# Second attention of a two-layer model: another order of rows on VectorE and ScalarE

**Profiler page.** One profiled execution on the slowest core, in us unless ns is written; L12 is line 12 of the kernel. 1 busy time (PEld: TensorE's weight loads), 2 busy tenths in 40 slices (PEclk: granted clock), 3 DMA queues, 4 the chain that ended last, 5 costly groups with the idle time before them and its releaser, 6 DMA issues. The chain is left out here.

```text
span 1249.3 us, 24378 instructions
## 1 busy us (share of the span) xinstructions
PE 1007.7 (81%) x9153; PEld 595.4 (48%) x9153; DVE 815.4 (65%) x1845; ACT 551.8 (44%) x1023; POOL 574.7 (46%) x652
## 2 busy tenths in 40 slices
PE   3767789999999999999999994888898999544320
PEld 2333444444444444444444433777777778443220
DVE  4455567776877777676456642889799889457022
ACT  1124445555455554555554432565665664210210
POOL 4535546557646575444544444532232320026346
PEclk9998789999999999999999995699999998755675
DMA  4785554446353543523512212423223321131332
GB/s 127 189 174 103 116 115 113 103 112 150 70 133 100 123 127 80 127 69 80 187 45 102 75 62 70 156 86 105 72 86 104 86 76 49 32 107 40 97 95 77
DMA packets 90052, 125.52 MB, mean 100 GB/s; under 512 B 10634, under 2 KB 58688, under 8 KB 86224
## 3 DMA queue, kind: packets, MB, share of 16 engines
q1 hardware_dynamic: 69072, 86.50, 27.7%
q10 hardware_dynamic: 18816, 34.09, 9.1%
q0 software_dynamic: 2048, 3.37, 0.9%
HBM read 92.10 MB, written 32.25 MB: 100 GB/s over the span
## 5 line engine op out<-in xcount | busy, mean ns | idle before, releaser
L542 POOL TENSOR_TENSOR a_gw<-a_half,a_wb 128x512 f32<-128x512 f32 x128 | 163.0, 1273 | 244.0 <-ACT a_half L629 207.9
L1002 DVE TENSOR_REDUCE a_nmax<-ps 128x2 f32<-128x512 f32 (+1 forms) x192 | 131.0, 686 | 66.0 <-PE ps L724 65.9
L584 ACT ACTIVATE a_pr<-ps 128x512 f32<-128x512 f32 x192 | 114.4, 598 | 125.5 <-PE ps L713 123.1
L848 PE MATMUL ps<-a_e_hT,e_wg 128*128 128x512 f32 x272 | 146.0, 618 | 0.7 <-ACT a_th L631 0.7
L1149 DVE SCALAR_TENSOR_TENSOR a_up<-a_th,ps 128x512 f32<-128x512 f32 x136 | 92.9, 683 | 80.9 <-PE ps L861 78.7
L870 PE MATMUL ps<-a_hm,e_wd 128*128 128x512 f32 x272 | 143.5, 609 | 0.6 <-DVE a_hm L1161 0.6
L861 PE MATMUL ps<-a_e_hT,e_wu 128*128 128x512 f32 x272 | 143.9, 611 | 0.0
L629 ACT ACTIVATE a_half<-ps 128x512 f32<-128x512 f32 x136 | 81.0, 596 | 104.9 <-PE ps L848 104.9
L1161 DVE TENSOR_TENSOR a_hm<-a_up,a_gw 128x512 f32<-128x512 f32 x128 | 112.0, 875 | 1.9 <-POOL a_gw L542 0.6
L1709 POOL TENSOR_TENSOR a_prod<-a_q,a_kp 128x768 f32<-128x768 f32 (+1 forms) x32 | 53.5, 1694 | 111.1 <-PE ps L1917 107.6
L680 PE MATMUL ps<-a_mask,identb 128*128 128x256 bf16 (+1 forms) x192 | 64.6, 337 | 28.1 <-DVE a_nmax L1002 10.2
(11 more groups left out here) (266 smaller groups left out, 2056.0 us busy)
## 6 DMA issues: line engine op xcount, KB each, us to landing
a_wb<-e_wT_d ACTq DMA_DIRECT2D x128, 256.0 KB, 3.2
a_gw<-a_gd_d SPq DMA_DIRECT2D x16, 1024.0 KB, 4.8
a_qs<-a_terms_d SPq DMA_DIRECT2D x32, 384.0 KB, 5.5
a_ks<-a_terms_d SPq DMA_DIRECT2D x32, 384.0 KB, 6.6
a_gd_d<-a_gc SPq DMA_DIRECT2D x64, 132.0 KB, 2.5
a_terms_d<-a_parts SPq DMA_DIRECT2D x32, 192.0 KB, 2.2
a_terms_d<-a_parts SPq DMA_DIRECT2D x32, 128.0 KB, 2.6
a_terms_d<-a_parts SPq DMA_DIRECT2D x32, 64.0 KB, 2.5
```

Source lines behind the costliest of these rows:

```text
L542: nc.gpsimd.tensor_tensor(gw[:, par], half[:, par], wb[:, (u - 1) % RING], ALU.mult).then_inc(weighted, 1)
L584: nc.scalar.activation(dst, src, ACT.Exp).then_inc(exp_done, 1)
L848: nc.tensor.matmul(ps[:, G_BANK, :], wg[:, u, :], e_hT[:, c.k % 2, :], start=True, stop=True).then_inc(gates_full, 1)
L1002: nc.vector.tensor_reduce(dst, src, AX_X, ALU.max, negate=True).then_inc(m_read, 1)
```

**Starting point.**

| what | before |
|---|---|
| median of three runs | 1253.83 us |
| the profiled execution: its own time | 1251.07 us |
| its span | 1249.3 us |
| TensorE (PE) busy | 1007.7 us, 81% |
| VectorE (DVE) busy | 815.4 us, 65% |
| ScalarE (ACT) busy | 551.8 us, 44% |
| GpSimd (POOL) busy | 574.7 us, 46% |
| near_logits, line 1989, 32 instructions | 59.2 us, 1892 ns each |
| rstd, line 1699, 16 instructions | 30.7 us, 1920 ns each |

**Task.**

```python
h = _layernorm(x) * (1 + ca) + sa
# _L1_attn_ref, on h:
q, k, v = split(h @ qkv_w.T + qkv_b)            # 16 heads of 8
qs = einsum('bhnd,od->bhno', q, scale_embed)
for i, o in enumerate(OFFSETS):
    lg = (q . shift(k, o)) * inv * (1 + qs[..., i]) + pos_bias[i]   # NEG where n < o
p = softmax(logits)
out = sum_i p[..., i] * shift(v, o_i) * if_gain
gate = sigmoid(h @ gate_w.T + gate_b)
x = x + ga * ((out * gate) @ out_w.T + out_b)
```

**Patch.** VectorE's list of steps begins with `gated` in place of `add_bias`, and `moments` comes ahead of `maxima`. On ScalarE `modulate` moves ahead of the second `take_p`, and the affine half of the gate becomes a step of its own, `gate_factors`, behind the exponentials. The instructions themselves are the same.

```diff
             def gate(b):
                 act.wait_ge(t_full, b.x * 3 + 1)
                 nc.scalar.activation(th[:], ps[:, 4, 0:L], ACT.Tanh, bias=hbg[:], scale=0.5).then_inc(th_done, 1)
+
+            def gate_factors(b):
                 act.wait_ge(th_done, b.x + 1)
                 nc.scalar.activation(gs[:], th[:], ACT.Identity, bias=ifg[:], scale=ifg[:]).then_inc(gs_done, 1)
...
-            run(act, [("T", take_p(0)), ("T", take_p(1)), ("A", modulate), ("T", take_p(2)), ("T", take_p(3)),
+            run(act, [("T", take_p(0)), ("A", modulate), ("T", take_p(1)), ("T", take_p(2)), ("T", take_p(3)),
                       ("A", queries_keys), ("A", factors), ("T", gate), ("D", projected), ("X", exps),
-                      ("X", values)])
+                      ("T", gate_factors), ("X", values)])
...
-            run(v, [("X", add_bias), ("D", gated), ("L", statistics), ("X", maxima), ("L", moments), ("X", shift),
+            run(v, [("D", gated), ("X", add_bias), ("L", statistics), ("L", moments), ("X", maxima), ("X", shift),
                     ("L", normalise), ("T", divide), ("T", weighted), ("D", residual), ("S", near_logits),
                     ("S", far_logits)])
```

**Forecast.** TensorE and VectorE were taken to pace each other in the second attention: at most 1.1 us from TensorE's loop, 1.5 us by VectorE's floor. Taking 0.9 us of 16 passes, about 14 us, gave 1240 us, range 1230 to 1253 us.

**Outcome.** The edit hardly moved the run time (-0.46%).

The changed kernel took 1251.0 us as the median of 20 runs (1240.47 to 1263.07); the kernel before took 1254.78 us in 20 runs of its own. The ratio is 0.9954, with a 95% interval of 0.9933 to 0.9975. It is formed from fast runs alone, without one slow run of the changed kernel (1263.07 us), and is not the ratio of the two medians, which lie 3.8 us apart. The ratio means 0.46% or 5.8 us of 1254.78 us (3.1 to 8.4 us by the interval): faster, but 5.8 us is less than half of the 14 us that were forecast.

A forecast was written before the change was run, and what follows sets the result against it.

The forecast's parts named there:

- The direction: Whole kernel: faster by over 1% at 0.52, within 1% at 0.38, slower by over 1% at 0.10.
- the wait that had to go: Second attention: TensorE idles after its transposes until VectorE writes the gated output; 1.1 us a pass, removed by gated first.
- 0.9 us in each of 16 passes: Second attention: combined gain of both VectorE moves, not additive, taken as 0.9 us of 16 passes, about 14 us.
- The step on the gated output's new wait: VectorE, done at 927.08, waits for gather until 928.15 where add_bias filled the time; TensorE should close most of it.
- The step on rstd: Moments ahead of maxima gives GpSimd 2.4 us more, removing VectorE's wait for rstd, 0.9 us a pass.
- The floor: Second attention: VectorE's own work allows no pass below about 16.8 us, so its floor allows a gain of 1.5 us.
- No instruction was added: Whole change: it reorders steps and adds no instruction.
- ScalarE's affine step: ScalarE's moved affine half of the gate is off the path, since it has until the next pass.
- The strongest way to the other side: TensorE doesn't get ahead; VectorE loses 1.1 us or more ahead of gated, saves only 0.9; about 1270 us.

**Why the prediction was wrong.**

The direction and the wait that had to go were right; the sum over 16 passes was not, and two smaller steps missed.

**What made the gain.** The main cause is that VectorE now writes the gated output before it adds the biases, so TensorE no longer waits for it ahead of `turn_tokens`, the transposes of the next normalised batch. That wait came to 10.8 us in ten passes before and to none after, and the eleven passes from the fifth `turn_tokens` to the 16th, called steady here, fell from 205.24 to 194.88 us. But a gain in the whole time takes both of VectorE's moves. With the gated output first and the moments put back behind the maxima, the median pass at a full clock (a granted clock of 1.00, the upper of the two levels) was still 17.34 us, against 18.48 us before and 17.07 us with both moves, but the kernel took 1254.25 us, ratio 1.0014. With the moments early and the biases put back ahead of the gated output, the pass was 19.03 us and the time 1260.35 us, ratio 1.0062. Both moves together gave 0.9954.

**The step that failed: 0.9 us in each of 16 passes.** The forecast took 0.9 us a pass, multiplied it by all 16 batches, which gave 14 us, and put the first and the last passes at no loss. In the profiled execution the steady passes gave 0.94 us each, just about that, but only eleven passes are steady. Ahead of them, while the pipeline fills, the kernel took 58.17 us instead of 56.72, and behind them, while it drains, 61.08 instead of 59.08. So 10.4 us less 3.4 us remain, 6.9 us, and the measured ratio says 5.8 us.

The drain's loss comes from the change: it is there although the granted clock was 0.92 against 0.88 before, and with the old order in the last passes alone the drain took 59.69 us. The filling's loss is for the most part the clock of that execution. TensorE's last steps there, from its head sums to the fifth `turn_tokens`, took 9.76 us at a granted clock of 0.65, against 8.75 us at 0.80 before; in the kernel with half of the subtraction of the maxima left out, the same steps took 6.62 us at 1.00. Even without the filling's 1.45 us the sum is 8.4 us and not 14 us.

**The step on the gated output's new wait.** The forecast saw that it would now wait for TensorE's gather where the biases used to fill the time, and expected TensorE to close most of that gap. It did not: VectorE waits there 25.1 us in 13 of 16 passes, against 8.4 us in 2 before. In the steady passes this costs nothing that the runs show, because TensorE paces them: with half of the subtraction of the maxima left out, VectorE had 12.07 us less to do in the eleven passes and they still took 195.83 us. Where the pipeline drains, the wait is on the path, since everything behind it on VectorE, and then TensorE's head sums, windows and gather, follow in turn.

**The step on rstd.** The forecast counted the vanishing wait for rstd, 0.9 us a pass (7.8 us over ten passes, so rather 0.8), as a gain that adds little to TensorE's. The wait did vanish, but the move was worth more than was thought: the kernel without it lost the whole gain, 0.60% or 7.5 us, uncertain by about 3.6 us. The trace accounts for 0.27 us a pass at a full clock, because the wait lies between the gated output and the normalised attention output that TensorE's head sums wait for (11.08 us with the wait, 10.57 us without). That is 3.0 us in the eleven steady passes; where the rest comes from stays open.

**The floor.** The forecast held that VectorE's own work allows no pass under 16.8 us, from a stretch of 20 us in which the engine was busy for 18.39. Over the eleven passes VectorE was busy for 16.60 us a pass before and for 16.19 us after, and two full-clock passes of the changed kernel took 16.37 and 16.77 us. The floor was too high, but no term of the sum depended on it.

**What held.** No instruction was added, and ScalarE's affine step is off the path: with it put back the ratio was 0.9956. The strongest way to the other side, that TensorE doesn't get ahead and the kernel takes 1270 us, did not come about.

**What the clock took.** At a full clock the median pass fell from 18.48 to 17.07 us, by 1.4 us, while the mean over all eleven passes fell by 0.94 us. Part of this is one pass: the median passes over one of 19.33 us at a full clock, in which TensorE stood idle for 1.57 us ahead of its transposes and waited for nothing that the profile shows. The mean of the full-clock passes fell by 1.0 us, from 18.34 to 17.29. In the changed kernel four passes, counted from one gated output to the next, had a granted clock of 0.82 to 0.91 and took 18.09 to 19.50 us; before there were three, at 0.91 and 0.92, of 18.85 to 20.66 us. So a lower clock goes with a longer pass in both kernels, and one trace is a matter of luck: three more kernels with the same order on VectorE took 195.20, 198.79 and 203.92 us for the eleven passes, at clocks of 0.97, 0.95 and 0.92. That the steady passes gave just the 0.9 us of the forecast is luck in part, and so is it that 6.9 us come so near to the 5.8 us of the ratio. Whether the change itself lowers the clock can't be told: the mean over the runs was 0.892 after it, and 0.896 and 0.892 in two sets of runs of the kernel before.

**What to carry to other kernels.**

A step that stands first in an engine's list and waits for another engine's last step closes a circle, and everything behind it in the list lengthens that circle; work that fills such a wait should be moved only if the other engine paces the loop. Price a gain per pass by the number of steady passes, and work out the first and last passes for themselves: in the drain here the circle of waits was on the path, and the change cost 2.0 us there. Two moves can be worth nothing or less apart and still gain together, so each should be undone alone before a gain is put down to one of them.

**What the runs showed of the hardware.**

A tiny operation of GpSimd can be held up for the whole length of a VectorE instruction. Before, the sum of the variance and eps, two elements on each partition, took 2.32 us in the 13 of 16 cases in which it came next to the subtraction of the maxima, which VectorE does in 2.4 us from two SBUF operands, and 0.20 us in the first three, ahead of any subtraction. In the changed kernel, where it comes next to the maxima themselves, a reduction with one operand, all 16 took 187 to 198 ns:

```profile
L1699 POOL TENSOR_TENSOR a_rstd<-a_mv,eps x16: 196/2317/2321, 758.6 to 1007.7; 128x2 f32<-128x2 f32 x16
L1699 POOL TENSOR_TENSOR a_rstd<-a_mv,eps x16: 187/194/198, 766.9 to 1008.5; 128x2 f32<-128x2 f32 x16
```

Those are the instruction's rows before and after (min/median/max ns, first and last start). The other way round, adding the biases took 2.85 us on average over its 16 instructions before: 2.94 to 3.13 us in nine cases in which it began beside one of GpSimd's products, and 2.46 us in four in which they were done or all but done. Behind the gated output it took 2.58 us on average: 2.45 us in the 14 cases in which the products were done, and 3.38 and 3.65 us in the first two, which began beside them. The Trainium skill, SBUF — State Buffer, section "Who interferes with whom", says that a VectorE instruction with two SBUF inputs contends with a GpSimd instruction that reads SBUF, that the ports they share are an exclusive lock, so that the order of issue decides which of the two blocks, and that tensor_reduce never contends on trn2. The trace agrees, with 2.32 us against 0.19 us. Of the 31.5 us by which GpSimd's busy time fell, 27.6 us are this one instruction (30.7 us before, 16 times 0.194 us now).
